# One shared small PSUM bank handed over in another order, and unused dense products before and at the start of the main loop

**Trace summary.** How to read it: one execution, slowest core, us unless ns; L and a number is a source line. 1 busy time by engine, 2 the same in 40 slices (tenths; PEclk the granted TensorE clock), 3 DMA queues, 4 the chain that set the end, 5 groups by cost and what they waited for, 6 DMA issues and landing times. The chain is left out here.

```text
span 341.8 us, 6251 instructions
## 1 busy us (share of the span) xinstructions
PE 278.7 (82%) x1914; PEld 157.9 (46%) x1914; DVE 186.3 (55%) x523; ACT 148.7 (44%) x352; POOL 160.7 (47%) x341
## 2 busy tenths in 40 slices
PE   2838965966998889979799997888986973999893
PEld 2413453622544435534444543443443531498792
DVE  3657625474474951963853484394375365166552
ACT  1012014025368566547626625852847741144330
POOL 8378404123346245228417413724528365247575
PEclk9969966595699965878955576995898597899997
DMA  8900040111011010011011010101100015223320
GB/s 268 382 26 1 2 108 2 49 45 30 2 32 33 21 32 12 10 32 54 7 33 59 0 29 24 44 24 34 39 2 32 1 43 214 86 86 99 93 67 19
DMA packets 19168, 18.60 MB, mean 54 GB/s; under 512 B 2736, under 2 KB 16560, under 8 KB 19008
## 3 DMA queue, kind: packets, MB, share of 16 engines
q1 hardware_dynamic: 15744, 10.22, 10.8%
q10 hardware_dynamic: 2016, 4.83, 3.9%
q0 software_dynamic: 1376, 3.16, 2.7%
HBM read 8.77 MB, written 5.34 MB: 41 GB/s over the span
## 5 line engine op out<-in xcount | busy, mean ns | idle before, releaser
L652 POOL TENSOR_SCALAR_AFFINE_SELECT arena<-arena 128x256 f32<-128x256 f32 x128 | 51.1, 424 | 104.5 <-ACT arena L526 104.2
L1208 DVE TENSOR_REDUCE mx<-PS 128x4 f32<-128x1024 f32 (+1 forms) x48 | 58.3, 1216 | 51.0 <-PE PS L835 50.7
L814 PE MATMUL PS<-arena,vst 128*64 128x256 f32 (+1 forms) x512 | 73.5, 422 | 4.8 <-POOL arena L652 4.8
L526 ACT ACTIVATE arena<-PS 128x768 f32<-128x768 f32 x64 | 51.7, 808 | 43.3 <-PE PS L800 42.9
L814 PEld LDWEIGHTS PS<-arena,vst 128*64 128x64 f32 x512 | 38.8, 170 | 38.2 <-issue 22.8
L1107 PE MATMUL PS<-second,vst 128*128 x152 | 31.5, 296 | 0.0
L800 PE MATMUL PS<-qs,ks 33*128 33x256 f16 (+1 forms) x256 | 26.1, 291 | 2.2 <-DMA qs<-mneg 2.2
L832 PE MATMUL PS<-ks,qs 32*128 32x256 f16 (+1 forms) x256 | 22.0, 279 | 6.7 <-DVE mx L1208 5.4
L835 PE MATMUL PS<-causal,identb 128*128 128x256 bf16 (+1 forms) x96 | 26.9, 368 | 0.0
L770 POOL DMA_INDIRECT out<-vst,where x19 | 18.8, 991 | 15.0 <-DVE vst L1478 10.3
L1107 PEld LDWEIGHTS PS<-second,vst 128*128 128x128 f32 x152 | 22.5, 191 | 0.2
(11 more groups left out here) (199 smaller groups left out, 498.0 us busy)
## 6 DMA issues: line engine op xcount, KB each, us to landing
vst<-sorted_rows SPq DMA_DIRECT2D x19, 128.5 KB
qs<-parts SPq DMA_DIRECT2D x64, 32.0 KB
ks<-parts SPq DMA_DIRECT2D x60, 32.0 KB
sorted_rows<-blank SPq DMA_DIRECT2D x4, 385.5 KB, 3.7
w<-pack ACTq DMA_DIRECT2D x1, 1040.5 KB, 9.7
X<-x SPq DMA_DIRECT2D x4, 256.0 KB, 8.5
second<-pack ACTq DMA_DIRECT2D x4, 256.0 KB, 10.6
w<-pack ACTq DMA_DIRECT2D x1, 674.0 KB, 7.4
```

What stands on the lines that cost most here:

```text
L526: act.activation(probs[:, u % RING, :].rearrange("p (j c) -> p j c", j=2), EX[u % 2], ACT.Exp, scale=SCALE).then_inc(exp_ok, 1)
L652: pool.affine_select(out=blocks, in_=blocks, compare_op=ALU.is_ge, fill=0.0, base=0, pattern=[[0, 2], [1, P]], channel_multiplier=-1).then ...
L814: ins = pe.matmul(weighted(b)[SIDE * j:SIDE * j + SIDE, u // 4, at:T], vst[:, par, key, h, :], probs[:, u % RING, (T + P) * j + first:(T + ...
L1208: dve.tensor_reduce(mx[:, par, of_tile, 2 * slot:2 * slot + 2 * heads].rearrange("p (m j) -> p m j", j=2), max_banks(b, v).rearrange("p j ...
```

**Old kernel.**

- median of 3 runs: 354.98 us (350.2 to 357.78)
- profiled execution: 343.87 us, span 341.8 us
- mean granted TensorE clock: 0.805
- PE busy: 278.7 us (82%)
- DVE busy: 186.3 us (55%)
- POOL busy: 160.7 us (47%)
- ACT busy: 148.7 us (44%)

**Task.**

```python
x = x + xattn(layernorm(x), ctx, ctx)       # FFT correlation, top 11 delays, gather
y = layernorm(x)
h = rmsnorm(y)
q = rope(h @ Wq.T)                          # 16 heads of 8
latent = layernorm(h @ Wdkv.T)              # 64 wide
k, v = rope(latent @ Wuk.T), latent @ Wuv.T
y = y + softmax(causal(q @ k.T / sqrt(8))) @ v @ Wo.T
top = argmax(rmsnorm(y) @ gate_w.T + gate_b)
y = y + W2[top] @ relu(W1[top] @ rmsnorm(y) + b1[top]) + b2[top]
x = x + y
```

**Change tried.** Within a step, `features` and `values` go ahead of `weigh`; the first half of `turn_maxima` goes from unit 6, behind `finish`, to unit 5, behind `weigh`; with it go the negation on ACT and, on DVE, the rotation of the keys, now ahead of `normalize`. On ACT the values' copy goes ahead of the side copies. On POOL the token scales go from unit 0 to unit 1, and the three row additions from unit 7 to unit 3 of the next step. `keep_warm` (there before) is called in new places: one product of 256 columns into bank 6 after each `maxima` of step -1, and two of 512 columns in each of the units 0 and 1 of step 0. Their results are never read.

```diff
--- before.py
+++ after.py
@@ -317,8 +317,8 @@
 
         def rows_due(i, u, par):
 
-            if u == 7 and has(i - 1) and has(i + 1):
-                yield i - 1, 1 - par
+            if u == 3 and has(i) and has(i - 2):
+                yield i - 2, par
             if i == B and u < 2:
                 yield B - 2 + u, u
 
@@ -552,26 +552,26 @@
                         act.activation(pad_at[:], PS[0:1, 0, 0:E], ACT.Copy).then_inc(pad_ok, 1)
                     if u == 1 and has(i) and has(i + 2):
                         latent_back(act, i + 2)
+                    if u == 2 and has(i) and has(i + 1):
+                        values_back(act, i + 1, 1 - par)
                     if u in (2, 3) and has(i - 1) and has(i):
 
                         if u == 2:
                             act.wait_ge(av_sb, i)
                             wait(act, attn_ok, 2 * (i - 1))
                         side_copies(act, (denom, numer)[u - 2], (32, 0)[u - 2], ((0, avs[:, 0:T]), (1, avs[:, T:2 * T])))
-                    if u == 2 and has(i) and has(i + 1):
-                        values_back(act, i + 1, 1 - par)
                     if u == 3 and has(i) and has(i + 2):
                         high_half(act, i + 2, 0, q_sum, q_hi)
                     if falls(i, u, -1, 3):
                         high_half(act, 1, 1, k_sum, k_hi)
                     if u == 4 and has(i) and has(i + 2):
                         latent_turned(act, i + 2)
-                    if u == 5 and has(i) and has(i + 2):
-                        high_half(act, i + 2, 1, k_sum, k_hi)
-                    if u == 6 and has(i + 1):
+                    if u == (5 if has(i) else 6) and has(i + 1):
                         negate(act, i + 1, 0)
                         if not has(i):
                             m_row(act, 0, 0)
+                    if u == 5 and has(i) and has(i + 2):
+                        high_half(act, i + 2, 1, k_sum, k_hi)
                     if u == 6 and has(i + 3):
                         scaled(act, i + 3)
                     if u == 7 and has(i + 3):
@@ -717,7 +717,7 @@
                 for u in range(UNITS):
                     if has(i):
                         mask(pool, UNITS * i + u, u)
-                    if u == 0 and has(i + 3):
+                    if u == (1 if has(i) else 0) and has(i + 3):
                         token_scales(pool, i + 3)
                     if u == 2 and has(i) and has(i + 2):
                         latent_scales(pool, i + 2)
@@ -1028,6 +1028,10 @@
                         scores(pe, i, par, u)
                     if u == 1 and has(i):
                         turn_maxima(pe, i, par, 1)
+                    if u == 0 and has(i) and has(i + 2):
+                        features(pe, i + 2)
+                    if u == 2 and has(i) and has(i + 1):
+                        values(pe, i + 1)
                     if u == 3 and has(i) and has(i + 2):
                         queries(pe, i + 2)
                     if u == 4 and has(i) and has(i + 2):
@@ -1036,12 +1040,12 @@
                         keys(pe, i + 2)
                     if u == 6 and has(i - 1) and has(i):
                         finish(pe, i - 1)
-                    if u == 6 and has(i + 1):
-                        turn_maxima(pe, i + 1, 1 - par, 0)
+                    if falls(i, u, -1, 6):
+                        turn_maxima(pe, 0, 0, 0)
                     if u >= 2 and has(i):
                         weigh(pe, i, par, u - 2)
-                    if u == 2 and has(i) and has(i + 1):
-                        values(pe, i + 1)
+                    if u == 5 and has(i) and has(i + 1):
+                        turn_maxima(pe, i + 1, 1 - par, 0)
                     if u < 2 and has(i - 1):
                         weigh(pe, i - 1, 1 - par, UNITS - 2 + u)
                     for b, _ in due(i, u, par, 6, (B, 1), (B, 3)):
@@ -1055,12 +1059,14 @@
                         finish(pe, i - 1)
                     if falls(i, u, -1, 2):
                         pe.wait_ge(latT_sb, 2)
+                    if i == 0 and u < 2:
+                        keep_warm(2, 6)
                     if u >= 2 and has(i + 1):
                         maxima(pe, i + 1, 1 - par, u - 2)
+                        if not has(i):
+                            keep_warm(1, 6, T)
                     if falls(i, u, -1, 2):
                         keys(pe, 1)
-                    if u == 0 and has(i) and has(i + 2):
-                        features(pe, i + 2)
                     if u == 1 and has(i) and has(i + 2):
                         latents(pe, i + 2)
 
@@ -1381,6 +1387,8 @@
                         last_normalized(dve, 1)
                     if u == 0 and has(i + 3):
                         token_stats(dve, i + 3)
+                    if u == 5 and has(i) and has(i + 2):
+                        rotate(dve, i + 2, MISC, k_pe, k_tmp, k_sum)
                     if u == 5 and has(i + 3):
                         token_biases(dve, i + 3)
                     if u == 2 and has(i) and has(i + 2):
@@ -1400,8 +1408,6 @@
 
                         for c in range(2):
                             normalize(dve, i - 1, c)
-                    if u == 5 and has(i) and has(i + 2):
-                        rotate(dve, i + 2, MISC, k_pe, k_tmp, k_sum)
                     if u == 6 and has(i - 1) and has(i):
                         second_residual(dve, i - 1)
                     if u >= 2 and has(i + 1):
```

**After the run.** The edit saved 9.3% of the run time.

The changed kernel took 315.47 us (median of 10, 312.39 to 323.08) against 347.07 us before (median of 10, 344.39 to 357.78): a ratio of 0.907, interval 0.903 to 0.911. The forecast was 343 us with a range of 332 to 354: right in direction, far too small. It took 12 us off the 355 us of three earlier runs; beside the changed kernel the one before took 347.07 us, and the gain is 31.6 us. The profiled execution after took 320.24 us, longer than the median.

The account below looks back on a forecast made before the run. TensorE was taken to bound the kernel, alone at half clock and waiting on nearly full VectorE at full clock. Gains of 5 us (shorter wait) and 9 (clock), minus 2 (unused products), gave 12 us less: 343 us, range 332 to 354.

Parts of the forecast that it names:

- The stall behind the output projection: After `finish`, the turned maxima need the bank the second residual still reads: six waits, 8.6 us in all.
- What the shorter wait gives directly: Turned maxima taken out from behind the second residual's read: over seven steps about 8 us at most, say 5.
- a hidden weighing: From the third step, `places` still waits in unit 6 behind a `weigh`; each step hides about 0.87 us of it.
- VectorE does limit the gain: VectorE, nearly full mid-step (1.93 of 2 us), limits some of the seven steps' gain: 5 us, not 8.
- The price per microsecond: About 95 us of the loop at half clock, estimated to cost some 35 us.
- a quarter of the half clock: Shorter stalls in the loop save a quarter of the half clock's estimated cost, 8 to 9 us.
- The unused products: Units 0 and 1: cost about 2.8 us, a good part filling stalls; may pay by the clock at the loop's start.

**Why the prediction was right in direction and far too small.**

The main cause is TensorE's clock, and the new order of hand-over is what keeps it up. In the profiles the loop went from 200.5 to 176.6 us; of the 23.9 us, 21.2 are less busy time of TensorE, although it also did the unused products: the same work at a higher clock. TensorE stood at half clock (1.2 GHz) for 95.8 us before and 34.1 after. The new order alone, without the unused products, took 314.07 us against 346.26, as fast as the whole change (315.47).

**The stall behind the output projection.** The prediction said that the turned maxima wait for the second residual's read and that the change takes them out from behind it. That is right: 8.6 us in six waits became none. It is also right that the clock falls behind this stall. The kernel before had four such stalls of 1.77 us at full clock, and within 2 us of each restart the clock had fallen; the four stretches behind them make up about 41 of its 95.8 us at half clock. In the old order with two unused products put into each stall, the clock fell behind none of them and stayed at full from 91 to 152 us.

**What the shorter wait gives directly: 5 us was fair at the old clock, too little at full clock.** The prediction let `places` wait for the same read in later steps and so counted only a hidden weighing. `places` waited 0.9 us in the whole run. At full clock a step between two turned maxima went from 22.7 us to 19.8, and with the turned maxima moved alone to 20.0; the next one took 20.8, against 22.6 with the stall filled. That is 2 to 3 us a step in place of about 0.7. At half clock the wait was only 0.68 us in place of 1.77, so there the gain is small: with the turned maxima moved alone and about as much half clock as before (99.0 and 95.8 us), the profile was 4.6 us shorter, an estimated 6 us for equal clocks. The next maxima products start 1.45 us after the projection in place of 3.57, so VectorE gets its next reduction earlier. VectorE does limit the gain, as the prediction said, but only in part: the waits for the row maxima grew from 4.1 to 7.8 us.

**The clock: a quarter was assumed, nearly two thirds came.** This is the step that failed. The price per microsecond was about right: the prediction put 95 us at half clock at some 35 us, 0.37 a microsecond; the profiles give 21.2 us plus about 3.8 us of unused products inside the loop, over 59.4 us less at half clock in the same stretch, 0.42 a microsecond. What failed is the share: the prediction let shorter stalls save a quarter of the half clock, 8 to 9 us, with no row behind it, and 61.7 of 95.8 us went, some 25 us at that price. The Trainium skill, "TensorE: Matmul & The Clock Gate", section "HAM oscillation", prices the throttled time at a half of it, which would be an estimated 31 us for the 61.7; the trace shows less, as a weighing takes 1.55 us at half clock against 0.87.

**The other moves were not priced at all.** The prediction spoke of the turned maxima only. That move alone, with its partners on ACT and DVE, took 333.73 us: 12.5 us of the 32.2 that the new order brings. With the GpSimd work moved to other units as well it took 326.77, with features and values ahead of the weighing 328.17, with both 314.07; by the two quickest executions of each kernel, either set brings about 10 us and both 18.3. In the profiles they take away the queries' wait for the values' copy (1.5 us in all) and shorten those for the features' copy (2.6 to 0.9) and for the masks (7.8 to 4.6), some 6 us together and less than they bring; the median clock rose with them from 0.83 to 0.85 and 0.88. That the clock carries this part too is the likely reading; which wait it hangs on is not shown.

**The unused products.** The prediction counted 2.8 us for those at the start of step 0, of which 2 stayed in the sum, and left open whether they pay through the clock. The size was low: a product of 512 columns stands as two records in the trace, two of them take 1.88 us at full clock, and so the four take about 3.8 us; with those of step -1 it is 7.1 us. They do keep the clock up at the start: alone in the old order there was no fall before 118 us, where the kernel before fell at 78. But with the order old, the first stall of 1.77 us behind the projection brought it down, and the kernel took 347.70 us against 346.26, 2% longer by the ratio. In the new order the medians show no gain from them (315.47 with, 314.07 without), but the two were not timed side by side, and the ratios to the kernel before, 0.907 and 0.927 with intervals that just touch, leave room for a small one.

**How much is clock and how much is wait.** One kernel, the new order with the old GpSimd, took 320.83 us at a mean clock of 0.868 and 340.44 at 0.793: 2.6 us for each hundredth. The kernel before ran at a median clock of 0.80 beside these, the new order at 0.88. By that an estimated 21 us of the 32 are clock and the rest shorter waits. The split is rough: straight lines through the executions of the other kernels give 1.3 to 2.8 us a hundredth, so 11 to 23 us, and a shorter wait changes the clock while a higher clock brings waits back.

What stays open is how long a half-clock stretch lasts and what starts those that no stall of 1.77 us stands before (at 78, 171 and 263 us of the kernel before). In these profiles the stretches run from 3 to 41 us, and the same kernel's executions differ in mean clock; no run here settles why.

**What to carry to other kernels.**

Where TensorE changes between two clocks, price a stall by what the clock does behind it, not by its length: look at the granted clock in short windows next to the longest waits, and add up the time at the lower level. Let a small product that shares a bank go ahead of the one whose reader is slow, and take away the small stalls in the same stretch too: here two sets of such moves were worth about 10 us each, though the waits that they shortened come to some 6 us for both. Unused products early on were no help while a later stall brought the clock down.

**What the runs showed of the hardware that was not expected.**

A single stall of 1.77 us, the only idle time of note from 114 to 122 us, came right before a fall at 118 us in the kernel with the unused products in the old order, after a long stretch at full clock (TensorE was busy 33.6 of the 38 us from 76 to 114). Behind all eight stalls of this length at full clock, four in this trace and four in that of the kernel before, the clock fell within 2 us of the restart; behind one of 0.89 us, at 253.66 us of the kernel before, it did not. With the stalls filled by unused products the clock held behind all six, at the price of the products' own time. A busy TensorE did not bring the clock back soon: with the turned maxima moved alone it stood at 0.50 from 155 to 193 us, and TensorE was busy 37.2 of these 38 us. And one core alone shows large differences between executions of one kernel: 320.83 to 340.44 us, in step with a mean granted clock of 0.868 down to 0.793. The Trainium skill, "TensorE: Matmul & The Clock Gate", section "What's actually happening", describes a gate with two levels set by how busy the array has been; the windows here agree, showing 1.00 and 0.50 and values between only where a window spans a change.
